# Where three of the four row blocks of values are made in a self attention

## The edit

Each opening keeps its normalisations and the values of row block 0. The value items of row blocks 1, 2 and 3 go to points 0, 1 and 2 of the first iteration, ahead of the key and query items that stand there. In the second and third layer the variance of the second token block thus follows two value items instead of four.

```diff
     nq, last = NQ[l], NQ[l] - 1
     rows = [[("v", l, r, g) for g in range(VG[l])] for r in range(KT)]
     if l == 0:
-        put("open", [("mean", 0, 0, 0), ("mean", 0, 0, 1), ("var", 0, 0, 0), ("var", 0, 0, 1)] + sum(rows, []))
+        put("open", [("mean", 0, 0, 0), ("mean", 0, 0, 1), ("var", 0, 0, 0), ("var", 0, 0, 1)] + rows[0])
     else:
-        put("open", [("mean", l, 0, 1)] + rows[0] + rows[1] + [("var", l, 0, 1)] + rows[2] + rows[3])
+        put("open", [("mean", l, 0, 1)] + rows[0] + [("var", l, 0, 1)])
     for tt in range(0, 1 + 1 // PPT[l]):
         put("open", projections(l, tt))
+    for r in range(1, KT):
+        put(("self", 0, r - 1), rows[r])
```

## What the kernel has to compute

```
h = layernorm(x) * g + b
q, k, v = heads(h @ wq), heads(h @ wk), heads(h @ wv)   # 16 heads
probs = softmax((q @ k.T) * head_width ** -0.5)          # 512 keys
x = x + (merge(probs @ v)) @ wo
```

## Where the time went without the edit

| what | value |
|---|---|
| time, median of 3 runs | 1262.49 us (1259.38 to 1350.78) |
| the profiled execution | 1254.22 us |
| span of its slowest core | 1252.4 us |
| spans of the 8 cores | 1237.7 to 1252.4 us |
| TensorE (PE) busy | 1104.2 us, 88% of the span |
| VectorE (DVE) busy | 847.9 us, 68% |
| ScalarE (ACT) busy | 721.5 us, 58% |
| GpSimd (POOL) busy | 531.6 us, 42% |
| mean granted TensorE clock of that core | 0.955 |

### Its profile

One profiled execution on the slowest core, in us unless ns is written; L12 is line 12 of the kernel. 1 busy time (PEld: TensorE's weight loads), 2 busy tenths in 40 slices (PEclk: granted clock), 3 DMA queues, 4 the chain that ended last, 5 costly groups with the idle time before them and its releaser, 6 DMA issues.

```text
span 1252.4 us, 16900 instructions; the slowest of 8 cores (1237.7 to 1252.4 us)
## 1 busy us (share of the span) xinstructions
PE 1104.2 (88%) x5592; PEld 790.5 (63%) x5592; DVE 847.9 (68%) x1068; ACT 721.5 (58%) x1788; POOL 531.6 (42%) x426
## 2 busy tenths in 40 slices
PE   8697889888988899877688879999999999899987
PEld 7565667666666666644456557645665888545666
DVE  1978999999999999999357654235653542245341
ACT  5577778778778778776267654444543133345222
POOL 0445566665565666666257622034542010035110
PEclk8798999999999999998889999999998999999898
DMA  4336422443324222221320013200002121200000
GB/s 113 93 81 170 138 66 71 86 108 119 93 60 139 66 70 71 66 70 35 107 111 2 2 34 135 101 1 1 2 1 101 35 102 34 100 2 1 1 2 8
DMA packets 45509, 81.31 MB, mean 65 GB/s; under 512 B 12272, under 2 KB 40944, under 8 KB 43248
## 3 DMA queue, kind: packets, MB, share of 16 engines
q1 hardware_dynamic: 45424, 80.23, 21.5%
HBM read 78.35 MB, written 1.90 MB: 64 GB/s over the span
## 4 chain that ended last, share of the span: by engine, by line
PE 39%; DVE 4%; ACT 4%; issue 3%; POOL 1%; DMA 0%; SPq 0%; DVEq 0%; ACTq 0%
PE PS L1285 5%; PE PS L1294 5%; PE PS L1372 5%; PE PS L1240 4%; PE PS L1311 3%; PE PS L1215 3%; PE PS L1221 3%; PE PS L1380 2%; PE PS L1229 2%; PE PS L1261 2%; PE PS L1248 1%; ACT probs L1495 1%; PE PS L1205 1%; PE PS L1358 1%; PE PS L1252 1%
## 5 line engine op out<-in xcount | busy, mean ns | idle before, releaser
L720 POOL TENSOR_TENSOR states_times_c<-states,b_c 128x768 f32<-128x768 f32 x192 | 332.5, 1734 | 238.2 <-DVE drives L770 190.3
L780 DVE TENSOR_TENSOR_SCAN states<-decays,drives 128x772 f32<-128x772 f32 x192 | 335.5, 1752 | 15.9 <-issue 8.8
L527 PE MATMUL Y<-states_times_c,identity 128*128 128x512 f32 (+1 forms) x768 | 278.8, 504 | 31.8 <-POOL states_times_c L720 24.9
L661 ACT ACTIVATE decays<-steps,minus_a 128x192 f32<-128x192 f32 x768 | 277.2, 407 | 40.6 <-DVE states L780 40.1
L1160 POOL TENSOR_TENSOR probs<-probs,inverse_sums 128x512 f32<-128x512 f32 x160 | 161.8, 1040 | 212.7 <-DVE inverse_sums L1662 212.7
L527 PEld LDWEIGHTS Y<-states_times_c,identity 128*128 128x128 f32 x768 | 144.4, 195 | 145.5 <-issue 101.3
L770 DVE TENSOR_TENSOR drives<-steps_times_x,b_c 128x768 f32<-128x768 f32 x192 | 204.3, 1068 | 9.5 <-DMA b_c<-bc_rows 9.5
L1495 ACT ACTIVATE probs<-PS,minus_max 128x512 f32<-128x512 f32 x160 | 108.6, 689 | 66.6 <-DVE minus_max L1656 66.6
L1656 DVE TENSOR_REDUCE minus_max<-PS 128x1 f32<-128x512 f32 x160 | 99.4, 682 | 28.4 <-PE PS L1285 28.3
L1294 PEld LDWEIGHTS PS<-identity,probs 128*128 128x128 f32 x640 | 71.9, 144 | 53.4 <-issue 37.5
L1294 PE MATMUL PS<-identity,probs 128*128 128x128 f32 x640 | 89.2, 284 | 11.9 <-ACT probs_turned L1502 11.9
(11 more groups left out here) (158 smaller groups left out, 1437.6 us busy)
## 6 DMA issues: line engine op xcount, KB each, us to landing
b_c<-bc_rows SPq DMA_DIRECT2D x192, 192.0 KB, 3.2
self_weights<-self_w SPq DMA_DIRECT2D x2, 3072.0 KB, 15.2
cross_weights<-cross_w SPq DMA_DIRECT2D x2, 3072.0 KB, 11.2
ff_weights<-ff_w SPq DMA_DIRECT2D x2, 3072.0 KB, 11.8
mamba_weights<-mamba_a SPq DMA_DIRECT2D x3, 1423.0 KB, 7.7
out_weights<-out_w SPq DMA_DIRECT2D x4, 1024.0 KB, 5.2
conv_diagonals<-diagonals SPq DMA_DIRECT2D x3, 1024.0 KB, 7.3
mamba_out_weights<-mamba_b SPq DMA_DIRECT2D x4, 512.0 KB, 8.8
```

The source lines that it names most:

```text
L527: mm = pe.matmul(Y[:, x:y], IDENT[:, :], G[:, g % NG, x:y], start=(s == 0), stop=(s == DS - 1), skip_group_check=True)
L661: ins = act.activation(scanned(DAR[:, g % NDA, :], n)[:, k, 1:1 + length], DT[:, n % 2, k * length:(k + 1) * length], ACT.Exp, scale=NEGA[ ...
L720: pool.tensor_tensor(blocks(G[:, g % NG, :], n), scanned(H[:, g % NHB, :], n)[:, :, 1:1 + length], BC[:, g % NBB, 1, 0:length].unsqueeze(1 ...
L780: dve.tensor_tensor_scan(H[:, g % NHB, 0:w], DAR[:, g % NDA, 0:w], U[:, g % NUB, 0:w], 0.0, ALU.mult, ALU.add).then_inc(s_scan, 1)
```

## A guess before measuring

TensorE was taken to bound the kernel. Second and third layer each: 10.3 us go, 10.3 + 4 - 0.6 = 13.7 us come, net +3.4; 2 x 3.4 + 1 (third layer) + 0 (first layer) = +8 us: 1270 us, range 1261 to 1281.

## Timing with the edit

Run time went up by 0.74%.

The changed kernel took 1268.74 us (median), the kernel before 1260.76 us over the same rounds. The ratio is 1.0074, 95% interval 1.005 to 1.0099: slower by 0.7%, about 9.3 us, with an interval of 6 to 12 us. (The ratio leaves out runs in which one half of the chip ran at a lower clock; the medians and their spread do not.)

A forecast was written before the change was run, and what follows sets the result against it.

The forecast's parts named there:

- TensorE bounds the stretch: Second and third layer, each: no product removed, six value products of 1.72 us leave the opening (10.3 us) for the first iteration.
- The wait at the single bank: First iteration: seven of eight products followed by a turn on the one PSUM bank, partly hidden behind transposes, about 4 us.
- The price of one wait: Turn on one bank, read from a key copy of 0.60 us in the opening before the change: 0.70 us.
- The choice of the core's half in the third layer: Third layer, after the normalisation: VectorE's choice of the core's half, no longer covered by value products, adds about 1 us.
- The first layer: Three products of 0.9 us each moved, only part shortens the opening; 1.1 us more ScalarE copies in the loop; taken as 0.
- The clock: Opening, second and third layer: the dip around the wait for normalisation (0.76 granted) should stay, only under the key products.
- The forecast's way to "not slower": Turns hide behind softmax waits and the clock dip shrinks (up to 1.7 us in each layer), giving about 1259 us.
- The idle time in the opening: Ahead of the opening's second half: TensorE's 2.55 us wait for VectorE's normalisation stays, as keys and queries need that result.

## Afterwards

### Why the prediction was right

**The main cause.** The forecast was 8 us more, 1270 us; the change made the kernel slower by a ratio of 1.0074 (about 9 us, 1268.74 us). In each of the second and third layer six value products (one block of 128 tokens by 512 columns of values) left the opening, where the normalisation and the first products stand and where they cost TensorE 1.72 us each, and went into the first iteration of scores and softmax, where they cost 2.5 us each: 15.2 us for six. There all products share one PSUM bank, and the next starts only after ScalarE or VectorE has emptied it, with TensorE idle for 0.69 us and the product's own 1.98 us instead of 1.72 to 1.81 us. With a second bank in the first iteration, and nothing else changed, that iteration grew by 9.7 us instead of 15.2 us and the kernel took 0.9976 of the time before. With the value products of the kernel before all put on one bank where they stood, the openings of the two layers grew from 23.7 us to 31.1 and 29.4 us, the first of them with a fall of the clock in it.

**The number is better than its terms.** Read from the traces, stage by stage, the change costs 11.7 us, where the forecast's terms gave 7.8 us; the timed 9 us, known to about 3 us, lies between the two. The terms that follow say what was missing.

**TensorE bounds the stretch, so moving gains nothing by itself: right.** The second layer's opening became 10.3 us shorter, exactly six times 1.72 us. With two banks the six products added 9.7 us to the first iteration, which is 10.3 us less the 0.6 us of idle time that was free there. All later iterations kept their lengths (8.5 to 8.6 us each while keys are still being made), but for 0.9 us that the end of the second layer's loop gave back, for a reason that is not known.

**The wait at the single bank: the right mechanism, a little too small.** The first iteration was to grow by 13.7 us, with about 4 us of it for waits at the bank. It grew by 15.2 us. Seven waits, partly hidden, were forecast. One is hidden whole, behind the turned probabilities of 0.88 us; the other six are not hidden at all, and their idle time, five times 0.69 us and once 0.52 us, is 4.0 us, as forecast. What the forecast left out is that a product that starts on an idle TensorE also takes longer: from start to start 2.67 us, of which 0.69 us are idle, instead of 1.72 us, so 0.26 us more each and 1.6 us for six. With a second bank in the changed kernel the iteration was 5.5 us shorter, 0.92 us for each of the six.

**The price of one wait: a right number from a row that did not show it.** The forecast took 0.70 us from the opening before the change, from the end of one key product to the start of the next on the same bank. TensorE did not wait there. The chain of waits of that kernel has a query product (L1229), which uses the other bank, in just that time:

```profile
825.04 0.86 PE PS L1229 x4
825.91 1.81 PE PS L1221 x4
```

The distance is the length of the query product, and the copy of 0.60 us ended behind it unseen. That TensorE really waits 0.69 us, the copy of 0.60 us and the hand-overs before and behind it, first shows in the changed kernel. That the forecast's 0.70 us agrees is in part luck: the length of the copy stood in its rows, the wait did not.

**The choice of the core's half in the third layer: right, and a second cost beside it was missed.** About 1 us was forecast for its coming out from under the value products. On the three cores whose clock stayed at 1.00 the third opening took 14.2 us where the second took 13.4 us: 0.8 us, with TensorE waiting 0.65 us for VectorE. On the other five it took 15.0 to 15.2 us, since the clock fell there (0.66 granted over 5 us on core 0). So the median grew by 1.7 us over the second opening, and about half of that is the clock. With one row block of values put back behind the variance the two openings took 14.2 and 14.1 us on all cores: the choice was covered again and the clock stayed.

**The first layer: taken as 0, measured about +1 us, little more than the scatter.** The opening gained 2.7 us and the loop lost 3.7 us. Openings of the same code differ by up to 0.6 us from run to run there (13.3 to 13.9 us in the changed form). The three products are half as wide, and each stands at a point of its own.

**The clock: right for the core it was read from, wrong as a statement on the kernel.** The forecast left the dip ahead of the second half of the opening where it was, under the key products. In the second layer, on that core, it is so: 0.78 granted from 813 to 820 us, and the first key product took 3.46 us. The seven other cores had no dip there in either of the two profiles: their openings took 23.7 us, not 25.2 us, and then 13.4 us, not 14.9 us. Another profile of what is in effect the kernel before had the dip on two cores. In the third layer one core had it before the change and five after it, and all eight in the run with the second bank; a cost of about 0.9 us in the median that the forecast did not have. What decides which core has it is not shown. The forecast's way to "not slower" was that the softmax waits hide the waits at the bank and the dip shrinks; one wait of seven was hidden, and the dip did not shrink.

**The idle time in the opening: right that it stays.** TensorE waited 2.55 us for the normalisation before and after. It stays because no value product was left to fill it, not because none can: row block 1 needs only the first token block, and put behind the variance its 3.4 us of products cost the opening 0.7 us.

The page "Perfetto Trace Analysis" of the Trainium skill says, in its section "Matmuls", that independent matmul groups should rotate through different PSUM banks, so that the evacuation (the copy out of the bank) of one overlaps the products of the next. These runs agree: 2.67 us from product to product on one bank, 1.72 to 1.8 us on two.

### What to carry to other kernels

Before work is moved from one stage to another on the engine that bounds both, compare what one piece costs in each place: here the same product took 1.72 us where two banks alternate and 2.67 us where one is shared. A price is read only where the engine really stands idle for it. Place work that is ready behind the instruction that starts a known wait: one row block put there took 7 us off the changed kernel. And read a clock dip on all cores and in every layer before it enters a sum, since a change can bring one to a place that had none.

### What the runs showed that was not expected

- Idle times of 0.5 to 0.7 us after nearly every product did not lower the clock in the first iteration: TensorE was busy 17.05 of 21.00 us with 1.00 granted throughout. The page "TensorE: Matmul & The Clock Gate" of the Trainium skill tells, in "A second HAM failure mode: psum-queue depth-cycling", of a kernel in which short idle times between groups of products made the clock swing; here the trace does not show it, and the measurement decides for this case.
- The same idle times were followed by a fall of the clock in one place and not in another. With the value products of the opening all on one bank, TensorE was busy 2.87 of 6.00 us in the second layer and was then granted 0.64 for 4 us (a mean over time at 2.4 and at 1.2 GHz), and the product in it took 3.41 us; all eight cores had this. In the third layer it was busy the same 2.87 of 6.00 us and was then granted 1.00, and no core had the fall. The idle times alone do not decide it, and what does is not shown.
- The bank of the attended values lies idle during the first iteration, and could be lent to the items for nothing: the second bank took 5.5 us off the first iteration in each of the two layers.
